# Packing a tile's output positions into words for TensorE's dynamic addresses

**Trace summary.** The page is one execution under the profiler, slowest core; times in us unless marked ns, Lnnn a source line. Parts: engine busy times, 40 slices in busy tenths (PEclk is TensorE's granted clock), DMA queues, the critical chain, the costliest instruction groups (busy, mean ns, idle before and its releaser), DMA issues. The chain is left out here.

```text
span 2205.7 us, 40806 instructions
## 1 busy us (share of the span) xinstructions
PE 1716.8 (78%) x12305; PEld 1279.9 (58%) x12306; DVE 1539.6 (70%) x2196; ACT 356.6 (16%) x869; POOL 1402.0 (64%) x1527
## 2 busy tenths in 40 slices
PE   1577777677767777677773998888999999977998
PEld 1466555565556555555552766665666666665655
DVE  7988877888888888888756775666666656542443
ACT  2121222222221222122220110111110101010200
POOL 5777776656665666666405777777777777777100
PEclk7587888888888888888876998988999999988999
DMA  5233322322232223322202222222323232324453
GB/s 141 69 90 84 85 78 72 91 66 77 72 87 67 77 70 82 78 75 72 64 22 61 63 61 61 60 58 81 99 85 96 70 94 77 105 60 152 153 196 132
DMA packets 194039, 186.57 MB, mean 85 GB/s; under 512 B 109132, under 2 KB 166973, under 8 KB 193946
## 3 DMA queue, kind: packets, MB, share of 16 engines
q0 software_dynamic: 45760, 93.81, 15.6%
q1 hardware_dynamic: 140134, 87.49, 13.9%
q10 hardware_dynamic: 8052, 4.04, 0.6%
HBM read 159.75 MB, written 25.47 MB: 84 GB/s over the span
## 5 line engine op out<-in xcount | busy, mean ns | idle before, releaser
L803 POOL DMA_INDIRECT ring<-h_rows,rel_idx x1312 | 1252.4, 955 | 511.7 <-issue 373.2
L974 DVE TENSOR_TENSOR rel_pick<-rel_src_row,dve_bank 128x1664 bf16<-128x1664 int32 (+1 forms) x268 | 486.5, 1816 | 288.4 <-PE rel_ps_p L1176 138.1
L1246 PEld LDWEIGHTS rel_ps_z<-rel_C,ring 128*128 128x128 f32 x3100 | 405.2, 200 | 87.0 <-issue 71.8
L1246 PE MATMUL rel_ps_z<-rel_C,ring 128*128 128x56 f32 x3100 | 406.9, 280 | 55.4 <-DMA ring<-h_rows,rel_idx 49.6
L1344 ACT ACTIVATE rel_ZT<-rel_ps_z 128x304 f32 x292 | 114.2, 426 | 1098.5 <-PE rel_ps_z L1246 1097.0
L1189 PE MATMUL rel_ps_p<-rel_h_parts,rel_pick 128*128 128x384 bf16 x1150 | 281.8, 379 | 0.0
L1176 PE MATMUL rel_ps_p<-rel_h_parts,rel_pick 128*128 128x384 bf16 x1100 | 210.1, 354 | 54.8 <-DVE rel_h_parts L962 22.0
L1334 ACT ACTIVATE rel_A<-rel_ps_a 128x500 f32 x292 | 165.5, 603 | 533.8 <-PE rel_ps_a L1133 508.2
L1176 PEld LDWEIGHTS rel_ps_p<-rel_h_parts,rel_pick 128*128 128x128 bf16 x1100 | 112.9, 105 | 141.0 <-issue 75.4
L1176 PE MATMUL carried<-rel_h_parts,rel_pick 128*128 128x384 bf16 x1100 | 186.2, 326 | 4.6 <-DVE rel_pick L974 3.0
L826 POOL DMA_INDIRECT ring<-h_rows,idx_table x102 | 106.5, 1044 | 119.6 <-POOLq L655 85.6
(11 more groups left out here) (227 smaller groups left out, 1750.2 us busy)
## 6 DMA issues: line engine op xcount, KB each, us to landing
ring<-h_rows,rel_idx POOLq DMA_INDIRECT x1312
A_slabs<-rel_A SPq DMA_DIRECT2D x25, 800.0 KB
A_slot<-A_slabs SPq DMA_DIRECT2D x25, 800.0 KB, 4.5
early_slot<-A_slabs SPq DMA_DIRECT2D x18, 896.0 KB
rel_types<-edge_types SPq DMA_DIRECT2D x97, 100.0 KB
rel_src_row<-in_src_dram SPq DMA_DIRECT2D x134, 64.0 KB, 3.1
last_slot<-A_slabs SPq DMA_DIRECT2D x4, 512.0 KB, 5.3
ring<-h_rows,idx_table POOLq DMA_INDIRECT x118
```

The source lines that it names most:

```text
L803: g_.indirect_dma_start(ring[:, s * CHUNK + i, :], None, rows_in, bass.IndirectOffsetOnAxis(ap=idx[which][:, n:n + 1], axis=0)).then_inc(l ...
L974: v.tensor_tensor(pick[:, b0:b0 + n, :], src_row[s][:, :].unsqueeze(1).to_broadcast(shape), node_ids[:, b0:b0 + n].unsqueeze(2).to_broadca ...
L1246: ins = m_.matmul(bank(ps_z[s], NB)[:, :, bass.ds(at[i], TW)], ring[:, first + i, :], C[s][:, i, :, :], start=False, stop=(i == n - 1))
```

**Timings so far.**

| | before |
|---|---|
| median of 3 runs | 2206.63 us (2200.32 to 2209.16) |
| the profiled execution's own time | 2207.51 us |
| its span in the profile | 2205.7 us, 40806 instructions |
| TensorE matmul busy | 1716.8 us (78%) |
| TensorE weight load busy | 1279.9 us (58%) |
| VectorE busy | 1539.6 us (70%) |
| GpSimd busy | 1402.0 us (64%) |
| ScalarE busy | 356.6 us (16%) |
| granted TensorE clock, mean | 0.864 of full speed |

**Reference program.**

```python
def _rel_layer(h, src, dst, etype, norm, V, comp, loop_w, bias, activation):
    c = comp[etype]
    ...
    for b in range(num_bases):
        xb = h @ V[b]
        m = m + c[:, b, None] * xb[src]
    m = m * norm
    agg = jax.ops.segment_sum(m, dst, num_segments=h.shape[0])
    out = agg + bias + h @ loop_w
    return jax.nn.relu(out) if activation else out
...
def _gcn_conv(x, W, b, src, dst, norm, num_nodes):
    h = x @ W
    msg = h[src] * norm[:, None]
    out = jax.ops.segment_sum(msg, dst, num_segments=num_nodes)
    return out + b
...
h = jnp.maximum(_layernorm(x, axis=-1), 0.0)
x = x + _L0_gnn_ref(h, src, dst, edge_type_200, edge_weight1, ...)   # two relational layers
h = jnp.maximum(_layernorm(x, axis=-1), 0.0)
x = x + _L1_gnn_ref(h, edge_index, ...)                              # two graph convolutions
```

**Patch.** The places of a chunk are no longer stored one to an integer. Four places of 5 bits and an edge of 3 bits above them make one word, so that two words hold the eight tiles and the two edges of a chunk; in the first layer a third word holds the four places of the half chunk, 4 bits each, and its edge. The preparation packs them with a chain of multiply-adds in float, exact below 2^23, and converts once. TensorE loads two or three words into registers instead of 10 or 15 integers, and each place is taken out where it is used: the word divided by a power of two, and the remainder by another. In the first layer the words of chunk c+1 are loaded within chunk c, behind its second part of the picks, into the other of two register sets. In the second layer the words of chunk c are loaded behind the picks of chunk c+1, which stand ahead of the sums of chunk c. The table half_row and the memset of pe_row are gone; a memset of the new tile edges takes its place.

```diff
...
@@ -368,19 +370,23 @@
             k.link(v.tensor_single_scalar(ia[:, :], t.idx[:, :], P - 1, ALU.bitwise_and))
             v.tensor_copy(t.src_lo[:, :], ia[:, :])
             k.link(v.tensor_tensor(by_chunk(at_f[:, :]), by_chunk(n0[0:1, :]), spread(start[0:1, 0:CHUNKS], 1), ALU.subtract))
-            v.tensor_copy(t.pe_row[:, :, 0:CHUNK], by_chunk(at_f[:, :]))
             second_lo = half_lo[0:1, 0:HALVES].rearrange("p (c h) -> p c h", h=2)[:, :, 1]
             k.link(v.tensor_tensor(half_at[:, :, :], by_chunk(n0[0:1, :])[:, :, HALF:CHUNK],
                                    second_lo.unsqueeze(2).to_broadcast([1, CHUNKS, HALF]), ALU.subtract))
-            v.tensor_copy(t.half_row[:, :, 0:HALF], half_at[:, :, :])
             k.link(v.tensor_tensor(half_edge[:, :], second_lo, by_chunk(n0[0:1, :])[:, :, HALF - 1], ALU.subtract))
             k.link(v.tensor_scalar(half_edge[:, :], half_edge[:, :], float(TW - 1), None, ALU.min))
-            v.tensor_copy(t.half_row[:, :, HALF], half_edge[:, :])
             last_n0 = by_chunk(n0[0:1, :])[:, 0:CHUNKS - 1, CHUNK - 1]
             k.link(v.tensor_tensor(edge_f[:, 0:CHUNKS - 1], start[0:1, 1:CHUNKS], last_n0, ALU.subtract))
             k.link(v.tensor_scalar(edge_f[:, 0:CHUNKS - 1], edge_f[:, 0:CHUNKS - 1], float(TW - 1), None, ALU.min))
-            v.tensor_copy(t.pe_row[:, 0:CHUNKS - 1, CHUNK], edge_f[:, 0:CHUNKS - 1])
-            v.tensor_copy(t.pe_row[:, 1:CHUNKS, CHUNK + 1], edge_f[:, 0:CHUNKS - 1])
+            k.link(v.tensor_copy(edges[:, 0:CHUNKS - 1, 0], edge_f[:, 0:CHUNKS - 1]))
+            k.link(v.tensor_copy(edges[:, 1:CHUNKS, 1], edge_f[:, 0:CHUNKS - 1]))
+            fours = at_f.rearrange("p (c h i) -> p c h i", h=2, i=HALF)
+            upper, halves = edges[:, :, :], half_edge[:, :]
+            for i in reversed(range(HALF)):
+                k.link(v.scalar_tensor_tensor(out=words_f[:, :, 0:2], in0=upper, scalar=float(1 << AT_BITS), in1=fours[:, :, :, i], op0=ALU.mult, op1=ALU.add))
+                k.link(v.scalar_tensor_tensor(out=words_f[:, :, 2], in0=halves, scalar=float(1 << HALF_BITS), in1=half_at[:, :, i], op0=ALU.mult, op1=ALU.add))
+                upper, halves = words_f[:, :, 0:2], words_f[:, :, 2]
+            v.tensor_copy(t.pe_row[:, :, 0:3], words_f[:, :, :])
             wide = [1, CHUNKS + 2, 2]
             k.link(v.tensor_tensor(copy_f[:, :, :], start[0:1, :].unsqueeze(2).to_broadcast(wide),
                                    copy_base.rearrange("p g j s -> p (g j) s"), ALU.subtract))
@@ -1083,9 +1089,25 @@
         @block.tensor
         def _(pe):
             m_ = nc.tensor
-            regs = [pe.alloc_register(f"{name}_at{i}") for i in range(PE_ROW)]
-            half_regs = [pe.alloc_register(f"{name}_half_at{i}") for i in range(HALF_ROW if layer == 0 else 0)]
-            ends = [[pe.alloc_register(f"{name}_end{k}_at{i}") for i in range(PE_ROW)] for k in range(2 if layer else 0)]
+            n_words = 2 if layer else 3
+            regs = [[pe.alloc_register(f"{name}_words{k}_{i}") for i in range(n_words)] for k in range(2)]
+            ends = [[pe.alloc_register(f"{name}_end{k}_{i}") for i in range(n_words)] for k in range(2 if layer else 0)]
+
+            def load_words(into, c):
+                pe.load(into, t.pe_row[0:1, bass.ds(c, 1), 0:n_words].rearrange("p a b -> p (a b)"))
+
+            def positions(words):
+
+                w = [pe.snap(r, min_val=0, max_val=(1 << 23) - 1) for r in words]
+                field = lambda k, shift, bits, top: ((w[k] // (1 << shift)) % (1 << bits)).with_bounds(min_val=0, max_val=top)
+                at = [field(i // HALF, AT_BITS * (i % HALF), AT_BITS, HALF_MAX_AT if layer == 0 and i < HALF else MAX_AT) for i in range(CHUNK)]
+                at += [field(h, EDGE_AT, 3, TW - 1) for h in range(2)]
+                if layer == 0:
+                    at += [field(2, HALF_BITS * i, HALF_BITS, HALF_MAX_AT) for i in range(HALF)] + [field(2, HALF_EDGE_AT, 3, TW - 1)]
+                return at
+
+            if layer == 0:
+                load_words(regs[0], 0)
             if layer == 0:
                 for m in range(AHEAD):
                     co.multiply(pe, m, m % 2)
@@ -1206,14 +1228,8 @@
                     c = g * CPG + j
                     if layer == 1 and is_group(g, GROUPS - 2) and j == 3:
                         for k, r in enumerate(ends):
-                            pe.load(r, t.pe_row[0:1, bass.ds(CHUNKS - 2 + k, 1), :].rearrange("p a b -> p (a b)"))
-                    pe.load(regs, t.pe_row[0:1, bass.ds(c, 1), :].rearrange("p a b -> p (a b)"))
-                    if layer == 0:
-                        pe.load(half_regs, t.half_row[0:1, bass.ds(c, 1), :].rearrange("p a b -> p (a b)"))
-                    limits = [MAX_AT] * CHUNK + [TW - 1] * 2 + [HALF_MAX_AT] * HALF + [TW - 1]
-                    if layer == 0:
-                        limits[0:HALF] = [HALF_MAX_AT] * HALF
-                    at = [pe.snap(r, min_val=0, max_val=limit) for r, limit in zip(regs + half_regs, limits)]
+                            load_words(r, CHUNKS - 2 + k)
+                    at = positions(regs[j % 2]) if layer == 0 else None
                     if layer == 0 and j == 1 and not is_first and not is_last:
                         out(g - 1, 1 - parity)
                     if layer == 0 and j == 2 and not is_first:
@@ -1230,8 +1246,13 @@
                         co.multiply(pe, c + AHEAD, j % 2)
                     if picks_here:
                         pick_sixth(nth, j, 1)
+                    if layer == 0 and not (isinstance(c, int) and c == CHUNKS - 1):
+                        load_words(regs[1 - j % 2], c + 1)
                     if layer == 1 and not (isinstance(c, int) and c + 1 >= PICKED):
                         pick_rows(c + 1, 1 - j % 2)
+                    if layer == 1:
+                        load_words(regs[0], c)
+                        at = positions(regs[0])
                     if layer == 1 and j == 0 and not (isinstance(g, int) and g < 2):
                         fin.pe_w1(pe, g - 2)
                     s, n = sum_edges(g, c, j, at)
@@ -1267,7 +1288,7 @@
                 degrees(GROUPS - 1)
             if layer == 1:
                 q, parity = GROUPS - 1, (GROUPS - 1) % 2
-                places = [[pe.snap(r, min_val=0, max_val=MAX_AT if i < CHUNK else TW - 1) for i, r in enumerate(end)] for end in ends]
+                places = [positions(end) for end in ends]
...
```

More of the change, by code:

```diff
@@ L68 @@
 HALF_ROW = HALF + 1
+WORDS, AT_BITS, EDGE_AT, HALF_BITS, HALF_EDGE_AT = 4, 5, 20, 4, 16
 PICK_HALVES = ((0, 13), (13, 12))
@@ L151, in prepare @@
         at_f, edge_f, copy_f = sb("at_f", [1, TILES], F32), sb("edge_f", [1, CHUNKS], F32), sb("copy_f", [1, CHUNKS + 2, 2], F32)
+        edges, words_f = sb("edges", [1, CHUNKS, 2], F32), sb("words_f", [1, CHUNKS, 3], F32)
         half_at, half_edge = sb("half_at", [1, CHUNKS, HALF], F32), sb("half_edge", [1, CHUNKS], F32)
@@ L256, in _ @@
             g.memset(wrong[:, :], 0.0).then_inc(consts_set, 1)
-            g.memset(t.pe_row[:, :, :], 0).then_inc(consts_set, 1)
+            g.memset(edges[:, :, :], 0.0).then_inc(consts_set, 1)
             pool.wait_ge(consts_set, 8)
@@ L1953, in program @@
         t.type_id = sb("type_id", [P, 2], F32)
-        t.pe_row, t.copy_at = sb("pe_row", [1, CHUNKS, PE_ROW], I32), sb("copy_at", [1, CHUNKS + 2, 2], I32)
+        t.pe_row, t.copy_at = sb("pe_row", [1, CHUNKS, WORDS], I32), sb("copy_at", [1, CHUNKS + 2, 2], I32)
         t.slow = sb("slow", [1, 1], I32)
@@ L1964, in program @@
         t.key = first_only.enter_context(nc.sbuf_tensor("key_table", [P, TILES], BF16, side="right"))
-        t.half_row = first_only.enter_context(nc.sbuf_tensor("half_row", [1, CHUNKS, HALF_ROW], I32, side="right"))
         t.half_copy_at = first_only.enter_context(nc.sbuf_tensor("half_copy_at", [1, CHUNKS + 2, 4], I32, side="right"))
```

**Estimate beforehand.** Once the reads at the chunk's start are gone, the next engine, GpSimd close behind VectorE's load, was to bound the first layer's gain. 2206.6 - 60 (first layer) - 5 (second) + 4 (packing) gave about 2146 us, between 2075 and 2215.

**Effect.** Faster: a run takes 5.9% less time than it did.

| | before | after |
|---|---|---|
| median | 2203.85 us (8 runs, 2198.94 to 2209.16) | 2074.28 us (8 runs, 2070.85 to 2078.01) |
| ratio, 95% interval | | 0.9413, 0.940 to 0.943 |
| profiled execution's own time | 2207.51 us | 2074.98 us |
| TensorE matmul busy | 1716.8 us | 1689.4 us |
| VectorE busy | 1539.6 us | 1531.4 us |

The page after shows nearly the same work in less time, and so the shares went up.

A forecast was written before the change was run, and what follows sets the result against it.

The forecast's parts named there:

- 60 us less in the first layer: First layer: the shorter stall at chunk starts wins about 60 us, half of the 125 us cap.
- the reads at the chunk's start as the stall: First layer: TensorE idles 259.8 us under "issue" where its sequencer reads 15 places, about 3 us in each of 87 chunks.
- VectorE and GpSimd as the next bounds: First layer, 980 us stretch: VectorE is busy for 804.4 us, GpSimd with time between gathers takes 854.5 us.
- a cap of 125 us: First layer, 110 to 1090 us: GpSimd's 854.5 us let the stretch shrink by no more than about 125 us.
- the half that was taken off: First layer: only half the 125 us counted, as not all idle time is reads and places gain a division and remainder.
- the 260 us of idle time: First layer: TensorE's three "issue" rows, 107.0, 93.3 and 59.5 us, said to be not all register reads.
- the strongest case for a slower kernel: Both layers: unhidden divisions and remainders, about 0.1 us each, cost 3.6 us a first-layer chunk against 3 won; slower 0.17.
- The 2270 us that was named for this case: Whole kernel: the time it ends near if the divisions and remainders, about 0.1 us each, are not hidden.
- the first layer's 0.6 us a chunk: First layer, slower case: 36 unhidden divisions and remainders cost 3.6 us a chunk against the 3 us won.
- the 2 us a chunk of the second layer: Second layer, slower case: 20 unhidden divisions and remainders cost 2 us a chunk, with TensorE busy for 633 of 740 us.
- The second layer: Second layer: the reads show only 15.6 us of idle TensorE time and gathers pace too, so 5 us is won.
- The packing in the preparation: Preparation: the chain that packs the words costs some 4 us, an estimate.

**Why the prediction was right in its direction and wrong in its size.**

The change packs 10 or 15 places of a chunk into two or three words, which TensorE's sequencer reads one chunk ahead or behind the picks, and takes each place out by a division and a remainder. The forecast was 2146 us, 60 us less in the first layer; the kernel took 2074.28 us against 2203.85 us before, a ratio of 0.9413 (0.940 to 0.943).

**The main cause.** Before, TensorE stood still at the start of most chunks of the first layer while its sequencer read 15 integers. The reads added up to 336 us there, 210 us of them in idle time of TensorE, of the 276 us of its idle time under "issue". After, the reads add up to 75 us, stand behind queued picks, and 0.6 us of them falls into idle time. The first layer went from 1053 to 918 us; TensorE now waits for VectorE instead (142 us), which is busy for 836 of the 918 us. Most of this is the number of words: with the words read at the start of the chunk, as the integers had been, the kernel took 2110.6 us, 94 of the 130 us. Reading ahead adds the other 36 us, and only for short reads: with the 15 integers read ahead, unpacked, the kernel took 2297.98 us, 93 us more than before the change.

**What was right.** The forecast named the reads at the chunk's start as the stall, VectorE and GpSimd as the next bounds, and the first layer as the place of the gain. With VectorE's degree sums cut short the changed kernel took 2041.67 us: 137 us less work of VectorE made the first layer 26 us shorter, so VectorE was on the path, and GpSimd, busy or between its gathers for 864 of the 892 us that were left, was close behind.

**The term that was mis-sized: 60 us for the first layer, which gave 135.** The forecast took a cap of 125 us, by which the layer could shrink before GpSimd bounds it, and halved it. Both steps made the term small.

First, the cap. It was worked out over 110 to 1090 us, a stretch that ends inside the first layer, whose last degree sum begins at 1163 us. With the window cut at the layer, the same sum is 1053 - (661.8 + 192.7) = 198 us for GpSimd and 1053 - 842.8 = 210 us for VectorE. A layer's slack has to be read from the whole layer.

Second, the half that was taken off, which is the larger error. One reason for it was that not all of the 260 us of idle time would be register reads, since the stall ahead of the output product was over twice that ahead of the matmul that clears a bank, "though both follow the same reads". They were the same reads in the program but not in duration: the read of ten integers lasted about 5 us in the second chunk of a group, where the output product follows it, 2.4 us in the fourth and 1.08 us in the first and third. Of the stall 210 us lay under the reads themselves, and most of the rest between them and under the register arithmetic behind them; nearly all of it went with the change. The trace held this before the change as well, in the row of the read's line (shortest 1077, median 1752, longest 5153 ns).

**The arithmetic.** The other reason for the half, and the strongest case for a slower kernel, was a division and a remainder for each place, at 0.1 us each if not hidden. The address arithmetic of a slab's matmul went from 37 to 116 ns, so the pair costs about 0.08 us together, and nearly all of it is hidden: with constant places, no reads and no arithmetic, the kernel took 2069.91 us, 4 us less. The 2270 us that was named for this case comes out of the first layer's 0.6 us a chunk and the packing (2206.6 + 98 x 0.6 + 4 = 2269 us); the 2 us a chunk of the second layer, named beside it, is not in it.

**The second layer** was forecast to give 5 us and gave none (790 and 793 us), though its reads fell from 171 to 53 us. TensorE's small stalls went, 15.6 us under "issue", and its waits for gathers grew, from 28.9 to 58.5 us, with GpSimd busy for 599 of the 793 us and between its gathers for 158 us more. That the gathers pace this layer is read from these rows; no run tested it.

**The packing in the preparation** was forecast at 4 us, from no row. Its multiply-adds last 0.5 and 0.3 us each, four of either, and the first degree sum begins 2.3 us later than before (124.9 and 122.6 us), so the term was of the right size.

**TensorE's clock** is not the main cause, but it has a part, which the forecast did not have. Of the 135 us, 99 are idle time of TensorE and 36 its busy time (768 to 732 us), while the granted clock of the layer went from 0.83 to 0.88 of the full 2.4 GHz. The output product, which followed the longest stall, shows it: of its 400 matmuls with V, 384 began at the lower of the two clock levels, 1.2 GHz, before, and 385 at 2.4 GHz after, and they took 423 and 287 ns each in the mean (rows before and after):

```profile
L556 PE MATMUL rel_ps_h<-V,rel_ZT 128*128 128x128 f32 x400 | 92.1, 423 | 112.7 <-issue 111.5 <-ACT rel_ZT L1344 1.2
```

```profile
L562 PE MATMUL rel_ps_h<-V,rel_ZT 128*128 128x128 f32 x400 | 52.9, 287 | 18.4 <-ACT rel_ZT L1365 18.4
```

With the words read at the start of the chunk the clock was 0.80 and the layer still 100 us shorter than before, 89 us of it idle time, so the clock does not make the gain. It may make much of what reading ahead adds to it: of those 35 us of the layer 10 are idle time and 25 busy time, at 0.88 in place of 0.80. With the 15 integers read ahead the whole 86 us that the layer lost are busy time, at 0.77, and the idle time stayed at 285 us. No run holds the clock fixed.

**What to carry to other kernels.**

Idle time under "issue" ahead of matmuls with dynamic addresses is a reason to look at the sequencer's reads by line: they are not counted as busy, and the part of them that falls into idle time of the engine (210 of 336 us here) is a first estimate of what can be won. Matmuls that follow a stall can cost more too, when they run at the lower clock, as the output product did here (423 ns against 287). Make the reads few words long before moving them; a long read that was moved ahead only moved the stall here, to a place where it cost 93 us more. Then take the cap from the whole stage, cut where the stage ends, by the busy time and gaps of the engine that comes next.

**What the runs showed of the hardware that was not expected.**

A read into registers is paid by the word: two words took 0.54 us, three 0.77, five 1.24 and ten 2.40 us, about 0.23 us for each word more. The Trainium skill, "Runtime: NRT & Kernel Launch", section "Instruction fetch mechanics", gives about 200 ns for each register of the loads that the runtime puts in. Those read from HBM, and the reads here from SBUF; the price of a word here is near that figure, except in the reads that follow.

The same ten integers took 1.08 us where the row begins at a multiple of 16 bytes from the table's start, and 2.40 us where it is 8 bytes off. With the table begun 8 bytes later the two swapped. Five integers took 0.60 us in every fourth chunk, whose row of 20 bytes begins so, and 1.24 us in the others. Why a read is shorter there was not tested.

The longest reads were in the second chunk of a group: 5 us before, 3.2 us in the median with the table shifted, though the row then begins at a multiple of 16 bytes, and up to 2.8 us for three words read at the chunk's start. They came about when the 800 KB store of the adjacency slab is issued (at 520.24 us in one group, with the read from 521.21 to 526.34 us). That the store is what slows them was not tested.
